# First cross-attention of a six-layer kernel: scores in two passes, the second with keys as rows, and no transposes of the weights

**Profile.** One profiled execution on the slowest core, in us unless ns is written; L12 is line 12 of the kernel. 1 busy time (PEld: TensorE's weight loads), 2 busy tenths in 40 slices (PEclk: granted clock), 3 DMA queues, 4 the chain that ended last, 5 costly groups with the idle time before them and its releaser, 6 DMA issues.

```text
span 2431.1 us, 51444 instructions
## 1 busy us (share of the span) xinstructions
PE 2166.2 (89%) x16672; PEld 1395.5 (57%) x16672; DVE 1566.6 (64%) x2899; ACT 1472.4 (61%) x2571; POOL 1113.9 (46%) x965
## 2 busy tenths in 40 slices
PE   7899998899998432989999999999999999997889
PEld 3566664566665221466655666656666556665776
DVE  3577772477774898466666667665676666673622
ACT  4488884488885242166666667665676666673411
POOL 3255452444553476036456456454564564564000
PEclk9899999899999755899999999999999999998759
DMA  6311112511110154000000000020000000002000
GB/s 214 128 52 45 47 36 105 182 52 45 48 48 13 68 174 144 35 8 8 0 6 6 6 6 6 5 71 7 8 6 0 6 6 6 6 0 86 1 1 9
DMA packets 51725, 103.56 MB, mean 43 GB/s; under 512 B 5497, under 2 KB 37548, under 8 KB 47404
## 3 DMA queue, kind: packets, MB, share of 16 engines
q1 hardware_dynamic: 51628, 102.33, 12.4%
HBM read 80.03 MB, written 22.28 MB: 42 GB/s over the span
## 4 chain that ended last, share of the span: by engine, by line
PE 76%; DVE 9%; ACT 7%; issue 5%; DMA 2%; POOL 0%; SPq 0%; ACTq 0%; DVEq 0%; POOLq 0%
PE proj_bank L1189 20%; PE out_bank L1271 8%; PE score_bank L1257 8%; PE score_bank L1060 7%; PE turn_bank L1073 5%; PE proj_bank L1073 5%; PE out_bank L1086 4%; PE score_bank L1086 4%; ACT RS L878 3%; ACT RS L915 3%; PE out_bank L1287 1%; DVE RS L341 1%; PE score_bank L1299 1%; DVE RS L1613 1%; PE score_bank L1374 1%
## 5 line engine op out<-in xcount | busy, mean ns | idle before, releaser
L705 POOL TENSOR_TENSOR RV<-RV,RS 128x512 f32<-128x512 f32 x480 | 612.8, 1277 | 60.2 <-ACT RS L878 23.1
L1506 DVE CUSTOM_DVE_ANT_0 RS<-score_bank,RX 128x512 f32<-128x512 f32 x512 | 351.9, 689 | 111.8 <-PE score_bank L1060 104.8
L1744 DVE TENSOR_TENSOR RK<-score_bank,RK 128x512 f32<-128x512 f32 (+1 forms) x400 | 263.8, 659 | 166.3 <-PE turn_bank L1257 81.0
L1767 DVE TENSOR_TENSOR RS<-RS,turn_bank 128x1024 f32<-128x1024 f32 (+1 forms) x288 | 311.6, 1156 | 85.2 <-PE turn_bank L1203 85.2
L915 ACT ACTIVATE RS<-score_bank 128x512 f32<-128x512 f32 (+1 forms) x432 | 247.4, 577 | 156.8 <-DVE RK L1744 122.7
L1257 PE MATMUL score_bank<-QR,RK 64*128 64x256 f32 x1632 | 291.4, 397 | 41.2 <-ACT RS L915 40.7
L778 ACT ACTIVATE RS<-RS,nmax 128x1024 f32<-128x1024 f32 x256 | 292.4, 1142 | 25.1 <-DVE nmax L1511 25.1
L705 POOL TENSOR_TENSOR RV<-RS 128x512 f32<-128x512 f32 x32 | 41.0, 1282 | 551.2 <-ACT RS L878 551.2
L878 ACT ACTIVATE RS<-RS 128x1024 f32<-128x1024 f32 (+1 forms) x288 | 288.9, 1010 | 2.6 <-DVE RS L1767 2.0
L1271 PE MATMUL out_bank<-RS,RV 128*64 128x256 f32 x2176 | 271.9, 389 | 2.5 <-ACT RS L878 2.5
L1257 PEld LDWEIGHTS score_bank<-QR,RK 64*128 64x128 f32 x1632 | 188.5, 186 | 134.1 <-ACT RS L915 89.5
(11 more groups left out here) (266 smaller groups left out, 3434.1 us busy)
## 6 DMA issues: line engine op xcount, KB each, us to landing
key_parts<-RK SPq DMA_DIRECT2D x32, 384.0 KB, 2.6
RK<-key_parts SPq DMA_DIRECT2D x32, 384.0 KB
RX<-ctxT_dram SPq DMA_DIRECT2D x8, 1024.0 KB, 10.1
RS<-mask_dram SPq DMA_DIRECT2D x4, 2048.0 KB, 11.0
RK<-key_parts SPq DMA_DIRECT2D x32, 256.0 KB
RX<-ctx_dram SPq DMA_DIRECT2D x16, 512.0 KB, 3.9
context_normed<-RX SPq DMA_DIRECT2D x16, 512.0 KB, 2.6
RX<-context_normed SPq DMA_DIRECT2D x16, 512.0 KB, 7.4
```

Of the source, the lines that this page charges most:

```text
L705: pool.tensor_tensor(acc[:, u, :], bank_c(u, 0) if n == 1 else acc[:, u, :], bank_c(u, n), ALU.add)\
L1506: dve.tensor_tensor_reduce(scoreA[:, u, t, n * 512:(n + 1) * 512], SP_[n % 2][:, :], maskb[:, t, n * 512:(n + 1) * 512], 1.0, NEG, ALU.add ...
L1744: ins = dve.tensor_tensor(run_max[:, 0:w], bank, run_max[:, 0:w], ALU.max)
L1767: dve.tensor_tensor(x, x, TP[0][:, S:2 * S].unsqueeze(1).broadcast_to(list(x.shape)), ALU.add)\
```

**Starting point.**

| what | value |
|---|---|
| time, median of 3 runs | 2437.6 us (2436.95 to 2439.29) |
| profiled execution | 2432.89 us, its span 2431.1 us |
| TensorE, VectorE, ScalarE, GpSimd busy | 2166.2, 1566.6, 1472.4, 1113.9 us |
| mean granted TensorE clock | 0.93 |
| heads of batch 0: first and last copy of an output bank by VectorE (L1517) | 112.7 and 385.3 us |
| first score of batch 0 and of batch 1 | 88.38 and 469.6 us |
| mask load, 2048 KB each | 11.0 us from issue to landing |
| GpSimd fill of 128x128 floats (L596) | 0.20 us |
| first TensorE product of the kernel | starts at 10.70 us |

**Reference program.**

```python
q = _proj(_layernorm(x), Wq, bq)      # (B, 16, 256, 16)
k = _proj(ctx, Wk, bk)                # (B, 16, 4096, 16)
v = _proj(ctx, Wv, bv)
scores = jnp.einsum('bhqd,bhkd->bhqk', q, k) / jnp.sqrt(jnp.float32(D_K))
scores = jnp.where(mask[:, None] == 0, -1000000000.0, scores)
p_attn = jax.nn.softmax(scores, axis=-1)
x = x + jnp.einsum('bhqk,bhkd->bhqd', p_attn, v).reshape(...) @ Wo.T + bo
```

**Change tried.** Scores are made twice. The first pass has queries as rows, two banks of 512 keys at a time; VectorE adds the mask, writes the sum to a place that nobody reads and keeps only the maximum. The negative maxima are split into three bf16 parts, turned by a small product into a row of 256 queries, copied by ScalarE into rows 96 to 98 of the query operand, against which the key operand has rows of ones. The second pass has 128 keys as rows and 256 queries as columns: a product with the identity puts the turned mask (a second copy, from a turned input) into the bank, and two products with 128 rows add score minus maximum. ScalarE takes the exponential from PSUM to SBUF, 512 columns at a time, and TensorE weights the values in groups of four key tiles for all 256 queries. A column of ones beside the values gives the denominators, which are summed and spread by eight more products of each half after the heads. Keys have four places instead of two, and live in another buffer; the masks come in eight pieces of 1 MB through two places. The fills of the key operand's rows 96 to 127 stand at the start of GpSimd's stream, and TensorE's first product waits for what follows them. The loops that these replace are left out of the diff where they are long; they stand in the kernel above.

```diff
+OUT_TAKEN_AT = 3
...
+MAX_AT = {0: (0,), 2: (1,), 3: (2,), 5: (3,), 6: (4,), 8: (5,), 9: (6,), 11: (7,)}
...
-        SP_ = [bank(f"score_bank{i}") for i in range(3)]
-        TP = [bank(f"turn_bank{i}") for i in range(2)]
-        OP = bank("out_bank")
-        PJ = [bank(f"proj_bank{i}") for i in range(2)]
+        def banks(name):
+            both = ctx.enter_context(nc.psum_tensor(name, [P, 1024], F32))
+            return both, [both[:, 0:512], both[:, 512:1024]]
+        WIDE0, (S0, S1) = banks("score_bank0")
+        WIDE1, (S2_, OP) = banks("score_bank1")
+        SP_ = [S0, S1, S2_]
+        TP = banks("turn_bank")[1]
+        PJ = banks("proj_bank")[1]
...
+        keyS = RS[:, 0:8192].bitcast(BF16).rearrange("p (u k) -> p u k", u=KEY_SLOTS)
+        qryS = RK[:, 4096:4608].bitcast(BF16).rearrange("p (u k) -> p u k", u=KEY_SLOTS)
+        expS = [PT[:, i, :] for i in range(4)] + [RK[:, 4608 + 512 * i:5120 + 512 * i] for i in range(4)]
+        unread = RX[:, 0:1024].bitcast(BF16).rearrange("p (u k) -> p u k", u=2)
+        identb = QR[:, 0:64].bitcast(BF16)
+        msplit = QR[:, 64:96].bitcast(BF16).rearrange("p (t c) -> p t c", t=QT)
...
+        maskT = RK[:, 0:4096].bitcast(BF16).rearrange("p (k q) -> p k q", q=S)
+        maskw = RS[:, 12288:16384].bitcast(I32).rearrange("p (s k) -> p s k", s=2)
...
-            pe.wait_ge(pa_rden, b + 1)
-            for t in range(QT):
-                mm = pe.transpose(TP[0][0:H, t * P:(t + 1) * P], rden[:, t, :], ident[:, :])
-            mm.then_inc(pa_rt, 1)
-            pe.wait_ge(pa_rtc, b + 1)
             for j in range(DC):
-                pe.matmul(PJ[j][:, 0:S], hselA[:, j, :], recT, start=True, stop=True)
+                for u in range(8):
+                    pe.matmul(PJ[j][:, 0:S], denA[:, u, :], OA[:, 8 * j + u, :], start=(u == 0), stop=(u == 7))
                 for u in range(8):
                     mm = pe.matmul(SP_[j][:, 0:S], selA[:, u, :], OA[:, 8 * j + u, :], start=(u == 0), stop=(u == 7))
...
+                def mask_piece(i):
+                    s_ = i % 2
+                    if i >= 2 or b:
+                        sp.wait_ge(mask_ready, 8 * b + i - 1)
+                    if i < 4:
+                        src = a["mask"][bass.ds(b, 1), i // 2 * P:(i // 2 + 1) * P, i % 2 * 2048:(i % 2 + 1) * 2048]\
+                            .rearrange("b p k -> p (b k)")
+                    else:
+                        src = a["maskT"][bass.ds(b, 1), :, (i - 4) * 2048:(i - 3) * 2048].rearrange("b p k -> p (b k)")
+                    sp.dma_start(maskw[:, s_, :], src).then_inc(mask_in[s_], 16)
+                if b:
+                    sp.wait_ge(pa_x, QT * b)
+                for i in range(2):
+                    mask_piece(i)
                 for e in range(4):
                     sp.wait_ge(kp_d[e], 64 * b + 64 + 16)
...
-                head_in(0, 0)
-                head_in(1, 1)
+                for h in range(3):
+                    head_in(h, h)
+                for i in range(2, 8):
+                    mask_piece(i)
+                sp.wait_ge(mask_ready, 8 * b + 8)
+                sp.dma_start(denA, a["denA"]).then_inc(sela_in, 16)
                 sp.wait_ge(pja_out, b * NPJ + RING + NPJ)
                 sp.dma_start(selA, a["selA"]).then_inc(sela_in, 16)
-                sp.dma_start(hselA, a["hselA"]).then_inc(sela_in, 16)
                 sp.dma_start(BOR, a["bo"]).then_inc(sela_in, 16)
-                with sp.Fori(1, H // 2) as p:
-                    for u in range(2):
-                        sp.wait_ge(A.scored, (b * H + 2 * p + u - 1) * A.ns + ONE)
-                        head_in(2 * p + u, u)
+                head_in(3, 3)
+                with sp.Fori(1, H // KEY_SLOTS) as p:
+                    for u in range(KEY_SLOTS):
+                        sp.wait_ge(a_scored, (b * H + KEY_SLOTS * p + u - KEY_SLOTS + 1) * EXP_STEPS)
+                        head_in(KEY_SLOTS * p + u, u)
...
+            pool.wait_ge(consts, 3)
+            pool.memset(RS[96:128, 0:8192], 0.0).then_inc(keys_one, 1)
+            pool.wait_ge(keys_one, 1)
+            pool.memset(RS[96:99, 0:8192].bitcast(BF16), 1.0).then_inc(keys_one, 1)
+            pool.wait_ge(keys_one, 2)
+            pool.tensor_copy(identb, ident[:, :]).then_inc(consts, 1)
+            pool.memset(QR[:, 64:96], 0.0).then_inc(consts, 1)
...
+                def maxima_rows(h, u):
+                    act.wait_ge(a_turned, b * H + h + 1 + ONE)
+                    act.activation(qryS[96:128, u, :], TURNED[96:128, 0:S], ACT.Copy).then_inc(a_rows, 1)
+                def out_taken(h):
+                    act.wait_ge(a_weighed, (b * H + h + 1) * 8 + 4)
+                    act.activation(OA[:, bass.ds(h, 1), :].rearrange("p a k -> p (a k)"), OT[:, 0:S], ACT.Copy)\
+                        .then_inc(a_out, 1)
+                def exps(h, u, first=False, last=False):
                     g = b * H + h
...
+                    for n in range(EXP_STEPS):
+                        act.wait_ge(a_scored, g * EXP_STEPS + n + 1)
+                        act.wait_ge(a_weighed, g * 8 + n // 2 + 1)
+                        act.activation(expS[n % 8], TP[n % 2], ACT.Exp).then_inc(a_exp, 1)
+                        if n == OUT_TAKEN_AT and not first:
+                            out_taken(h - 1)
+                    if not last:
+                        maxima_rows(h + 1, (u + 1) % KEY_SLOTS)
...
-            pe.wait_ge(consts, 3)
+            pe.wait_ge(consts, 5)
...
+                def maximum_scores(h, u, i):
                     g = b * H + h
...
+                    t, c = divmod(i, 4)
+                    if i == 0:
+                        pe.wait_ge(ks_in[u], (b * (H // KEY_SLOTS) + (h - u) // KEY_SLOTS + 1) * QK_IN)
+                    pe.wait_ge(a_max_taken, g * MAX_STEPS + i + 1)
+                    for k in range(2):
+                        mm = pe.matmul([WIDE0, WIDE1][i % 2][:, k * 512:(k + 1) * 512],
+                                       qryS[0:96, u, t * P:(t + 1) * P],
+                                       keyS[0:96, u, c * 1024 + k * 512:c * 1024 + (k + 1) * 512],
+                                       start=True, stop=True)
+                    mm.then_inc(a_max_mm, 1)
+                def turn_maxima(h):
+                    pe.wait_ge(a_split, (b * H + h + 1) * 3)
+                    for t in range(QT):
+                        mm = pe.matmul(TURNED[96:128, t * P:(t + 1) * P], msplit[:, t, :], identb, start=True, stop=True)
+                    mm.then_inc(a_turned, 1)
+                def exponents(h, u, n):
+                    g = b * H + h
                     if n == 0:
+                        pe.wait_ge(a_rows, g + 1)
+                    pe.wait_ge(a_exp, g * EXP_STEPS + n + 1)
+                    pe.matmul(TP[n % 2], identb, maskT[:, 2 * n:2 * n + 2, :].rearrange("p k q -> p (k q)"),
+                              start=True, stop=False, skip_group_check=True)
+                    for k in range(2):
+                        mm = pe.matmul(TP[n % 2][:, k * S:(k + 1) * S],
+                                       keyS[:, u, (2 * n + k) * P:(2 * n + k + 1) * P], qryS[:, u, :],
+                                       start=False, stop=True, skip_group_check=True)
+                    mm.then_inc(a_scored, 1)
+                def weigh(h, v, j):
+                    g = b * H + h
+                    if j == 0:
+                        pe.wait_ge(a_out, g + ONE)
+                        pe.wait_ge(vh_zero, 2 * b + 2)
+                        pe.wait_ge(vh_ready, g + 1)
+                    pe.wait_ge(a_exp, g * EXP_STEPS + 2 * j + 2 + 2)
+                    for k in range(4 * j, 4 * j + 4):
+                        c = k % 4
+                        mm = pe.matmul(OT[32 * c:32 * c + 32, 0:S], VH[:, v, k, :],
+                                       expS[k // 2 % 8][:, k % 2 * S:(k % 2 + 1) * S], start=k < 4, stop=k >= 28,
                                        skip_group_check=True)
-                    mm.then_inc(A.weighed, 1)
+                    mm.then_inc(a_weighed, 1)
                 def head(h, u, first=False, last=False):
...
+                    for n in range(EXP_STEPS):
+                        exponents(h, u, n)
+                        if not last:
+                            for i in MAX_AT.get(n, ()):
+                                maximum_scores(h + 1, (u + 1) % KEY_SLOTS, i)
+                        if n == EXP_STEPS - 1 and not last:
+                            turn_maxima(h + 1)
+                        if n == 1 and not first:
+                            weigh(h - 1, (u - 1) % 2, 7)
+                        elif n > 1 and n % 2 == 1:
+                            weigh(h, u % 2, n // 2 - 1)
+                pe.wait_ge(keys_one, 2)
+                for i in range(MAX_STEPS):
+                    maximum_scores(0, 0, i)
+                turn_maxima(0)
+                for h in range(KEY_SLOTS):
```

(162 more changed lines are left out.)

94 lines of the change are left out of this document (26 added, 68 removed).

**Forecast.** TensorE was taken to bound the loop over heads. From 2437.6 us: minus 16 for the loop, plus 24 for masks, 10 for denominators and 8 for fills, about 2464 us; range 2422 to 2503.

**Outcome.** New time over old: 1.034, so slower.

The changed kernel takes 2518.3 us (median of 4 runs, 2515.9 to 2522.4) against 2437.3 us before (median of 4): a ratio of 1.034, with a 95% interval of 1.032 to 1.036. It is 81 us slower, outside the predicted range. Its profiled execution has a span of 2514.0 us and a mean granted clock of 0.913 (before: 0.93). The lower mean goes with two long waits of TensorE: it did nothing from 98 to 141 us and from 520 to 560 us, and in both the granted clock was 0.50, the lower of its two levels.

What follows compares the result with a forecast made beforehand.

Steps and rivals of the forecast that it cites:

- The mask term: Before each batch's first maximum: 8 MB of masks a batch, converted at 2.7 us a piece, plus 24 us for both batches.
- The loop: Loop over heads, bound by TensorE: 17.4 us a head instead of 17.9, minus 16 us over 32 heads.
- the turning: TensorE's turning in the old loop, 0.53 us of each 1.12 us step; removing it saves 8.5 us a head.
- The two waits between ScalarE and TensorE: In each head: 0.75 us before the first weighting, 0.35 or more before the next head.
- The fills: New GpSimd fills of 8192 and 16384 elements hold TensorE's first product: plus 8 us.
- After the heads: Outside the loop: denominators cost another 2 x 3.7 us of products a batch, less 3 us: plus 10 us.
- The way to the other side: New waits hide and masks load early: loop gives 51 us against 30, time 2417 us; faster by over 0.2%: 0.25.

**Why the prediction had the direction and missed the size.**

The change was forecast 26 us slower, 2464 us, with 2422 to 2503 as the range; it is 81 us slower, 2518.3 us. The direction came out for the reason given: what stands around the loop over heads costs more than the loop gains. The profiled spans differ by 82.9 us, 57 more than forecast: the mask accounts for 53 of them, the fills and the work after the heads add 8, and the loop gives back 5.

**Main cause.** Before the first maximum of each batch, TensorE waits 45.4 and 43.9 us, because six of the eight 1 MB pieces of the mask land late: they are queued behind the loads of three heads, and those loads keep the 16 DMA engines busy for only about a fifth of their time, as much as three engines of 16. The share was 0.17 to 0.21 at 62 to 78 GB/s in four of five stretches while they ran (0.30 at 98 in the fifth), against 1.0 at 430 GB/s with the mask in flight. Issuing them took 28.5 us, and the two mask pieces behind them 20.7 us more; over the last 8 us of these the share was 0.11 to 0.13, so most of the DMA engines had nothing left to do while two pieces of mask were still incomplete. With a head's same bytes cut into transfers of 16 rows, and the order unchanged, the share was about 1, the two pieces landed in 7.3 us and the kernel took 2469.4 us, 48.9 less; with the masks put ahead of the second and third head, 2475.6 us. Without the transfers of the second 4 MB of mask it still took 2503.6 us, so the volume is the smaller part, 14.7 us.

The Trainium skill, page "DMA: Bandwidth & Descriptors", section "Why a DMA increments its semaphore by 16 and not by 1", says that a transfer runs on the largest number of DMA engines, up to 16, that divides the slowest dimension of more than one on both sides. By that rule, a view of 3 blocks of 16 rows against 48 rows gets 3 engines, one of 2 blocks against 32 rows gets 2, and 16 rows against 16 get 16; the shares measured, 0.19 with the blocks and 1.06 with 16 rows each, agree with it.

**The mask term (step that failed).** The prediction put the longer load and conversion of the masks, "behind three heads of loads", at 24 us for both batches. The stretch that ends with VectorE's first maximum grew by 50.8 us in batch 0, of which 13.2 are the late start of TensorE, and by 39.7 us in batch 1: 77 us for the mask. The term has no time of its own for the three heads' loads, at whatever rate they run. The row for it was in the trace of before, 64 GB/s at a share of 0.20 from 74 to 84 us, and was not among the rows that the prediction used. A smaller slip went the other way: the conversion row of 5.33 us covers two instructions of 4096 columns, so that a piece of 2048 takes 1.23 us, not 2.7.

**The loop (held).** Forecast 17.4 us a head and a gain of 16; measured 17.2 and 21. Removing the turning and adding mask products and a second score came out as the sum said: 0.45 for mask product and two scores where 0.44 to 0.49 was taken, 0.57 for a weighting group of twice the columns, as estimated. The two waits between ScalarE and TensorE, for the copied output and for the copied maxima, were 0.53 and 0.65 (forecast 0.75 and 0.35).

**The fills (right cause named, wrong path and size).** The new fills were forecast at 8 us, since TensorE's first product waits for what follows them in GpSimd's stream. The 8 does not follow from the figure beside it: 24576 elements at 0.2 us per 128 are 38 us, while the two fills took 20.7. TensorE starts 13.2 us later, at 23.86 instead of 10.70. The path named was nearly as long, as what follows the fills ends at 23.14, but it was not the last: with that wait satisfied ahead of the fills the kernel took 2518.8 us, the same. The fill of 16384 elements holds VectorE's normalisation, four instructions of 1.38 us together before, 14.7 us now, which end at 23.73. With half as many elements the fill took half as long and TensorE began 6.8 us earlier. The Trainium skill, page "SBUF — State Buffer", section "Who interferes with whom", says that VectorE in a performance mode that uses two ports and GpSimd exclude each other for a whole instruction; the two durations, 13.75 and 14.7 us, agree; that VectorE ran in such a mode is not seen in any row.

**After the heads (nearly held).** Forecast 10 us for both batches, where its terms, 2 x 3.7 us of products less 3, give 8.8 for two batches; measured 8.3 + 4.7 = 13. The added products, 3.5 us for each half, are there; the reciprocals of 256 columns, 1.76 us each where the one of 32 columns took 0.35, were not in the sum.

**The way to the other side.** The kernel would have been faster, at 2417 us, with masks that load early and waits that hide. The waits did not hide (1.5 us idle of the 17.2 of a head), and six of the eight mask pieces of batch 0 landed at 122.8 us or later.

What stays open: the best of these variants is still 1.35% slower than the kernel before. By the stretches of the run with loads of 16 rows, that is the fills (13 us), what was added after the heads (13) and 16 us a batch that the mask still costs, against the loop's 21 us; no run took all of them away together. Nor did a run cut only the key loads or only the query loads of a head finer.

**What to carry to other kernels.**

Before more data is put behind a load, read the rate and the share of the DMA engines while that load runs alone. Here a share of 0.2 was the sign of transfers cut for few engines, and what stood behind them in the queue came late. Cutting them so that both sides begin with a dimension of 16 took the share to about 1; the mask pieces, which begin with 128 rows on both sides, had it from the start. And a gain inside a loop, here 0.5 to 0.7 us a head, has to be set against what its operands cost before the loop, once for every batch, where TensorE has nothing else to do.

**What the hardware showed that was not expected.**

- A fill on GpSimd took its time by the elements of a partition, not by bytes or partitions: 6.92 us for 8192 floats on 32 partitions, 13.75 us for 16384 bf16 on 3 partitions, 6.92 us for 8192 floats on 3.
- While the fill of 16384 elements ran, a normalisation of VectorE from SBUF to SBUF on other data stood still, and the group of four ended at 23.73 us, 1.16 us after the fill (22.57). Not every instruction of VectorE was held: four that gather statistics of the same input ran from 4.34 us in 1.40 us, 0.41 each, beside the fill of zeros (1.84 to 8.76).
- Loads that keep few DMA engines busy went with a slow issue of the queue: single issues of 3.3 to 5.2 us while the loads of heads were in flight, 0.42 us for nearly all (1.02 at most) when the same bytes were spread over 16.
- VectorE's reciprocal of 128x256 floats from PSUM takes 1.76 us; a product of the same size, in SBUF, took 0.42.
- Eight records of 128x256 floats in the four quarters of the columns pass in 0.57 us, 0.07 us each; 16 records of the same size over full columns take 3.45 us (429.43 to the start of the next group at 432.88), 0.22 each.
